# Row sums of the second attention taken from a ones column, scaled per four query tiles on GpSimd, with signs of one item in eight written by ScalarE

## The chip, the cores and the metric

The kernel runs on one core of a Trainium2 chip. The metric is the device time of one execution in microseconds. The kernel before took 1220.84 us in the median of three runs (1219.69 to 1224.03). The engines are called by their jobs here: TensorE multiplies matrices, Vector (DVE in the rows), Scalar (ACT) and GpSimd (POOL) work element by element, and SP issues the transfers. In the rows PE is TensorE and PEld its weight loads.

## The reference, cut to what matters

Four stages follow each other, each a layer normalisation, a block, another layer normalisation and a residual: a causal attention with 16 heads of 64, a mixture of 8 experts, a second attention with 16 heads of 8, and a feed-forward block. The change touches the second attention alone. Its input is 2 batches of 1024 tokens with 128 features:

```python
scores = jnp.einsum('bhsd,bhtd->bhst', q, k) / math.sqrt(float(DH))
mask = jnp.tril(jnp.ones((S, S), dtype=scores.dtype))
scores = scores * mask
scores = jnp.where(scores == 0.0, -jnp.inf, scores)
attn = jax.nn.softmax(scores, axis=-1)
out = jnp.einsum('bhst,bhtd->bhsd', attn, v)
out = out.transpose(0, 2, 1, 3).reshape(B, S, D)
return out @ wo.T
```

Not only the keys behind the query are left out, but every score that is exactly zero. So the mask can't be a fixed table: each score must be compared with zero.

## The kernel before, in words

**Items.** The second attention (`k == 1` in the code) is cut into 256 items. An item is one head and one query tile of 128 tokens against all keys up to it, so its width n is 128, 256, ... 1024, and each width occurs 32 times. Four heads of one query tile form a group (item numbers 4g to 4g+3, called h0 to h3 here). Eight groups form a half: the tiles of four heads of one batch, alternately in rising and in falling width. There are 8 halves and 64 groups. All engines run through a written-out list of steps, one step for each item, and wait for each other by semaphores.

**One item, engine by engine.** TensorE writes the scores into one of two PSUM buffers `pS` (L1256), adds the causal penalty with a small product (L1262), and may write the buffer again once Vector has taken the row maximum of the item two before. Vector makes a penalty `Zb` of -1e30 for scores that are exactly zero (`mask`, L973), then adds it to the scores and takes the row maximum in one custom instruction (`maximum`, L988, which writes `Sm` and `nmax`). Scalar takes the exponential (`exponential`, L742); its `accum_out` also sums each row into `den`, and shows as a second instruction, ACTIVATION_READ_ACCUMULATOR. TensorE transposes the result in pieces of 128 columns (L1295) into three PSUM buffers `pT`, and Scalar copies them to `PT` (`rounds_out`, L722). The transposes of item i are issued in step i+2, so in step j Scalar copies those of item j-2 and then takes the exponential of item j.

**One group.** Four steps behind the group's last item, TensorE multiplies `PT` with the values (`values`, L1218) into `pO`, eight rows for each head, at partitions 0, 32, 64 and 96. The row sums get there by a path of their own: Vector inverts them (`reciprocals`, L955) and repeats each over 32 columns (`spread`, L962, `rdb`), TensorE transposes that beside the product (L1207), Scalar copies it to `rs` (`factors_out`, L698), and Vector multiplies product and factors into `attn1T` (`outputs`, L945). Vector's `reciprocals` stands between mask and maximum of h1, `spread` behind the maximum of h1, and `outputs` between mask and maximum of h0, of a later group each time.

**Around it.** The first 60 steps also carry the second batch's normalisation, projections and rotary products (NORM_STEPS, ROTATE_STEPS, SECOND_BATCH). GpSimd has rotary products there and nothing afterwards. SP gathers the rows of `attn1T` that are in use into `compact` when a half is done (L528). Behind the attention TensorE waits for the last output, multiplies `compact` with the output weights (L1435), and the layer normalisation of the next stage begins, batch 0 first.

Of the kernel before, what the change touches and what calls it, by code (L numbers as in the profile page):

```python
# [50 lines left out]
QUEUED = 4  # L51
NMASK = 3
# [11 lines left out]
C_IDENT, C_CAUSAL, C_UPPER, C_IOTA, C_END = 0, 128, 256, 384, 392  # L64


def constant_table():
# [6 lines left out]
    c[:, C_IOTA:C_IOTA + E] = np.arange(E)  # L74
    return c
# [24 lines left out]
class Attention:  # L100
# [3 lines left out]
    def __init__(self, heads, turns, copies, project):  # L104
# [10 lines left out]
        self.at_step = [[] for _ in range(self.n + 8)]  # L115
        self.copied = {"act": 0, "dve": 0}
# [7 lines left out]
        for step in range(self.n + 8):  # L124
# [27 lines left out]

    def side_copied(self, what, args):
        return self.rounds[self.side(what, args)][2]["act"]

    def group(self, i):
        return i // self.heads

# [36 lines left out]
def build(nc, x, w0, wo0, router_w, router_b, w1, b1, w2, b2, wl1, wo1, fast_bT, w_fc, w_proj, uT, v, gate,  # L195
          consts, rotary, out):
    with ExitStack() as ctx:
# [38 lines left out]
        V1 = at(32, "V1", [P, NT, P])  # L236
        Zb = at(40, "Zb", [P, NMASK, S], BF16)
        Sm = at(46, "Sm", [P, NMASK, S])
        parts1 = at(58, "parts1", [P, PARTS, S], BF16)
# [9 lines left out]
        rdb = at(128, "rdb", [P, 2, P])  # L249
        rs = at(129, "rs", [P, 2, P])  # L250
# [21 lines left out]
        ident = cst[:, C_IDENT:C_IDENT + P]  # L272
        den0 = sb("den0", [P, 2, HPC, ST])
        rden0 = sb("rden0", [P, HPC, ST])
        factorsT = sb("factorsT", [HPC * ST, P])
        den = sb("den", [P, 4, HPG])
        rden = sb("rden", [P, 2, HPG])
# [27 lines left out]
        rsb0 = wq_t[:, :, :].rearrange("p t f -> p (t f)")  # L305

# [34 lines left out]
        names = ["s", "mx", "z", "p", "t", "cp_act", "cp_dve", "rd1", "rd", "o", "rs", "n"]  # L341
        A = [{n: sem(f"a{k}_{n}") for n in names} for k in range(2)]
        proj1, proj1_copied = sem("proj1"), sem("proj1_copied")
        pO_cleared = sem("pO_cleared")
        rope_cos, rope_sin, rope_done, part_a, part_v, part_stored = sem("rope_cos"), sem("rope_sin"), sem("rope_done"), sem("part_a"), sem("part_v"), sem("part_stored")
# [44 lines left out]
        def _(sp):  # L390
# [129 lines left out]
            def gather(half):  # L520
# [4 lines left out]
                sp.wait_ge(A[1]["n"], (half + 1) * ST)  # L525
# [24 lines left out]
        def _(pool):  # L550
# [81 lines left out]


            for b in range(B):
# [7 lines left out]
                for j in banks:  # L642
                    power_of(2, 1, j)
                pool.wait_ge(ld_rot, 32)
                for i in (2 * b, 2 * b + 1):
# [4 lines left out]
                    pool.tensor_tensor(rotated(i, 1), rotated(i, 1), sin[:, :], ALU.mult).then_inc(rope_sin, 1)  # L650
            powers(3)
# [4 lines left out]
        def _(act):  # L656
# [24 lines left out]
            def projected1(j, what, p):  # L681
                if what == 4:
                    return nc.scalar.copy(V1[:, j * TPB:(j + 1) * TPB, :], p)
                return nc.scalar.copy(rotated(j // 2 * 2 + what // 2, what % 2)[:, j % 2 * BANK:(j % 2 + 1) * BANK], p)

            def part(i, j):
                if i == 3 and j == 0:
                    act.wait_ge(part_stored, STORED + 16 * PARTS * PARTS)
                if j == 0:
                    act.wait_ge(rope_done, i + 1)  # L690
# [3 lines left out]

# [799 lines left out]
```

## Time and profile before

| what | value |
|---|---|
| runs | 1219.69, 1220.84, 1224.03 us |
| profiled execution, span | 1218.3 us |
| busy over the span | TensorE 90%, Vector 71%, Scalar 67%, GpSimd 29% |
| the second attention's first mask | starts at 739.80 us |
| its last output | ends at 1161.95 us |

The span runs from the first to the last instruction of the profiled execution; it is the only time that is shown of that execution, and the runs' times have a little more around it. A busy share is a mean over stages that have different limits, so the change has to be read from the second attention's own stretch. Consecutive instructions of one engine can overlap by some tens of nanoseconds, so busy times add up to more than the time that passed; what an instruction costs is read from the distance between the starts of its neighbours in a timeline.

### The profile page before, as it was taken

The page shows a single profiled execution, that of the slowest core. Times are in us where ns is not written, and L with a number is a line of the kernel's source. Part 1 is how long each engine was busy: PE and PEld are TensorE (multiplying, and loading weights), DVE is VectorE, ACT ScalarE, POOL GpSimd, SP SyncE. Part 2 cuts the span into 40 slices and gives each one's busy share as a digit, 9 for nine tenths or more (in the row PEclk, how much of TensorE's full clock was granted, in tenths as well). Part 3 has the DMA queues.
Part 4 walks back from the last instruction along what each step waited for, and adds up shares of the span by engine and source line. Part 5 has one row for each costly group of instructions (what it writes and reads, how often), then busy time and mean ns, then how long its engine had stood idle before and what let it go on. Part 6 is the DMA issues. An engine that isn't in the chain of part 4 may idle for free.

```text
span 1218.3 us, 27937 instructions
## 1 busy us (share of the span) xinstructions
PE 1101.8 (90%) x10106; PEld 835.3 (69%) x10106; DVE 862.1 (71%) x2486; ACT 814.3 (67%) x1915; POOL 349.4 (29%) x345
## 2 busy tenths in 40 slices
PE   5999999999999999999899995988888888888866
PEld 3787878888878788889577663665556556556645
DVE  6655656565656565656423647999999999999964
ACT  3666676667666666750234443998889989989943
POOL 1884645546464545504000302010000000000033
PEclk8999999999999999999699996997999999999989
DMA  6222222222232232200111044022310202100001
GB/s 164 60 70 65 75 62 60 58 77 67 60 75 72 71 77 71 70 20 21 40 35 36 27 142 62 1 41 88 66 30 17 45 2 45 31 16 6 2 5 35
DMA packets 35322, 62.87 MB, mean 52 GB/s; under 512 B 4811, under 2 KB 18147, under 8 KB 35187
## 3 DMA queue, kind: packets, MB, share of 16 engines
q1 hardware_dynamic: 35186, 61.09, 20.7%
q8 instruction: 82, 1.34, 0.4%
q14 instruction: 54, 0.43, 0.1%
HBM read 27.39 MB, written 7.47 MB: 29 GB/s over the span
## 4 chain that ended last, share of the span: by engine, by line
PE 57%; DVE 18%; issue 11%; ACT 6%; POOL 5%; DMA 2%; SPq 1%; ACTq 0%; POOLq 0%; DVEq 0%
PE pT L1295 12%; PE pO L1218 12%; PE pS L1256 10%; DVE Zb L973 9%; PE pS L1362 5%; PE pT L1166 3%; ACT probs L742 3%; DVE Sm L988 3%; PE pT L1375 3%; PE pS L1330 2%; PE pT L1170 2%; ACT PT L722 1%; PE pS L1461 1%; DVE stats L833 1%; POOL Kl L609 1%
## 5 line engine op out<-in xcount | busy, mean ns | idle before, releaser
L1295 PE MATMUL pT<-cst,probs 128*128 128x128 f32 x2304 | 367.1, 286 | 53.7 <-ACT probs L742 50.5
L1295 PEld LDWEIGHTS pT<-cst,probs 128*128 128x128 f32 x2304 | 255.9, 142 | 148.5 <-ACT probs L742 100.1
L742 ACT ACTIVATE probs<-probs,nmax 128x128 f32<-128x128 f32 (+7 forms) x256 | 198.7, 776 | 130.5 <-DVE nmax L983 129.6
L722 ACT COPY PT<-pT 128x512 f32<-128x512 f32 (+3 forms) x576 | 263.8, 481 | 15.5 <-PE pT L1295 14.5
L983 DVE CUSTOM_DVE_ANT_0 probs<-pS,causal_wide 128x128 f32<-128x128 f32 (+7 forms) x256 | 192.2, 751 | 91.4 <-PE pS L1256 83.8
L1218 PE MATMUL pO<-PT,V 128*64 128x128 f32 (+1 forms) x4608 | 233.4, 281 | 1.9 <-DVE attnT L942 1.1
L742 ACT ACTIVATE probs<-Sm,nmax 128x128 f32<-128x128 f32 (+7 forms) x256 | 199.5, 779 | 51.3 <-DVE nmax L988 46.4
L1218 PEld LDWEIGHTS pO<-PT,V 128*64 128x64 f32 (+1 forms) x4608 | 181.2, 114 | 35.5 <-issue 20.1
L973 DVE TENSOR_SCALAR Zb<-pS 128x128 bf16<-128x128 f32 (+7 forms) x256 | 192.7, 753 | 12.8 <-PE pS L1262 12.4
L988 DVE CUSTOM_DVE_ANT_0 Sm<-pS,Zb 128x128 f32<-128x128 f32 (+7 forms) x256 | 193.4, 755 | 4.5
L566 POOL TENSOR_TENSOR rstd<-rstd,power 128x4 f32<-128x4 f32 x32 | 32.6, 1019 | 533.3 <-DVE rstd L840 533.3
L1025 DVE COPY PT<-pT 128x256 f32<-128x256 f32 (+3 forms) x192 | 100.0, 521 | 116.0 <-PE pT L1295 114.7
L1256 PE MATMUL pS<-Kh,Qs 128*128 128x512 f32 (+2 forms) x384 | 158.9, 423 | 5.9 <-DMA Kl<-Kl 5.9
L1256 PE MATMUL pS<-Kl,Qs 128*128 128x512 f32 (+2 forms) x384 | 128.8, 344 | 0.0
L1256 PE MATMUL pS<-KS,QS 72*128 72x512 bf16 (+3 forms) x384 | 108.3, 336 | 16.5 <-DVE nmax L988 8.5
L1256 PEld LDWEIGHTS pS<-Kh,Qs 128*128 128x128 f32 x384 | 73.3, 191 | 26.5 <-issue 20.4
L1256 PEld LDWEIGHTS pS<-Kl,Qs 128*128 128x128 f32 x384 | 73.5, 191 | 20.3 <-issue 14.6
L783 ACT ACTIVATE hT<-pS,b1s 128x512 f32<-128x512 f32 x64 | 43.8, 687 | 61.9 <-PE pS L1362 61.9
L609 POOL TENSOR_TENSOR Kl<-raw,Kh 64x512 fp32r<-64x512 f32 x60 | 76.5, 1275 | 4.8
L609 POOL TENSOR_TENSOR Ql<-raw,Qs 64x512 fp32r<-64x512 f32 x60 | 76.5, 1275 | 4.8
L1122 DVE SCALAR_TENSOR_TENSOR acc<-pT,router,acc 128x128 f32<-128x128 f32 x112 | 31.5, 345 | 63.0 <-PE pT L1375 63.0
L629 POOL TENSOR_TENSOR attnT<-attnT,wq_t 128x1024 f32<-128x1024 f32 x16 | 38.2, 2391 | 117.5 <-DMA wq_t<-factors 116.9
(189 smaller groups left out, 1337.9 us busy)
## 6 DMA issues: line engine op xcount, KB each, us to landing
wq_t<-factors SPq DMA_DIRECT2D x32, 256.0 KB, 4.0
Qs<-Ql SPq DMA_DIRECT2D x30, 256.0 KB, 3.8
Kh<-Kh SPq DMA_DIRECT2D x30, 256.0 KB, 3.6
Kl<-Kl SPq DMA_DIRECT2D x30, 256.0 KB, 4.6
split_q<-parts SPq DMA_DIRECT2D x18, 256.0 KB, 3.5
KS<-split_k SPq DMA_DIRECT2D x24, 192.0 KB
QS<-split_q SPq DMA_DIRECT2D x8, 512.0 KB
w1s<-in_w SPq DMA_DIRECT2D x16, 128.0 KB, 2.3
```

Source lines behind the costliest of these rows:

```text
L609: i = pool.tensor_tensor(low[h], source[rows[h], :], high[h].bitcast(F32), ALU.subtract)
L722: nc.scalar.copy(PT[:, g % 2, h, k0 * P:(k0 + nk) * P], pT[r % TBANKS][:, 0:nk * P])\
L742: nc.scalar.activation(probs[:, i % NPROB, 0:n], src[:, 0:n], ACT.Exp, bias=nmax[:, i % 4:i % 4 + 1], scale=-1.0, accum_out=total).then_in ...
L783: nc.scalar.activation(hT[:, m % 2, f, j * BANK:(j + 1) * BANK], bank[u % 4 if m < E else u % 2], ACT.Gelu, bias=b1s[:, m % E, f:f + 1]).t ...
L973: nc.vector.tensor_scalar(Zb[:, i % NMASK, 0:n], pS[i % 2][:, 0:n], 0.0, MASKED, ALU.is_equal, ALU.mult).then_inc(a["z"], 1)
L983: nc.vector.tensor_tensor_reduce(probs[:, i % NPROB, 0:n], pS[i % 2][:, shift(k, qt):shift(k, qt) + n], causal_wide[:, S - n:S], -1.0, 3e3 ...
L988: nc.vector.tensor_tensor_reduce(Sm[:, i % NMASK, 0:n], pS[i % 2][:, 0:n], Zb[:, i % NMASK, 0:n], -(DH1 ** -0.5), 3e38, ALU.add, ALU.min, ...
L1025: nc.vector.tensor_copy(PT[:, gg % 2, hh, k0 * P:(k0 + nk) * P], pT[r % TBANKS][:, 0:nk * P])\
L1218: m = nc.tensor.matmul(pO[rows, 0:P], v, PT[:, g % 2, h, kt * P:(kt + 1) * P], start=(kt == 0), stop=(kt == qt), skip_group_check=True)
L1256: m = nc.tensor.matmul(pS[i % 2][:, (off + c0) * P:(off + c1) * P], lhs, keys[:, b if k == 0 else half % 2, h, c0 * P:c1 * P], start=(n == 0),
L1295: m = nc.tensor.transpose(pT[r % TBANKS][:, kt * P:(kt + 1) * P], probs[:, item % NPROB, (k0 + kt) * P:(k0 + kt + 1) * P], ident)
L1362: nc.tensor.matmul(bank[u % 4 if m < E else u % 2], w1s[:, m % 2, f * P:(f + 1) * P], xnT[:, j * BANK:(j + 1) * BANK], start=True, stop=Tr ...
```

## The change

The values `V1` get a ninth column of ones for each head, so that the product leaves the row sum in a ninth row beside the eight outputs. The exponential no longer sums (`accum_out` is None). Inverting, spreading, transposing and copying per group go away, and `outputs` becomes a plain copy of product and sums together.

The scaling is done for chunks of four query tiles, 16 in all. In step 16q+22 TensorE picks the sums of chunk q out of `attn1T` by four products with a selecting matrix `sums` (round "D"), and Vector inverts the 128x16 result. GpSimd spreads it to 128x512 (`normalise`). In step 16q+26 TensorE transposes that in four pieces (round "F"), Scalar copies the 128x512 result to SBUF, and GpSimd multiplies the chunk of `attn1T` in place. SP's gathers wait for that multiplication.

For the last head (h3) of every second group, 32 items of 256, Scalar writes the sign of the scores as bf16 into `Zb` (`signs`), one step ahead and in front of the previous item's exponential; Vector then makes the penalty from `Zb` itself instead of from PSUM. Buffers are laid out anew; `spread1` and `factor1` use weights' space that is no longer needed.

```diff
+    def signed(self, i):
+        return i < self.n and self.heads > 2 and self.items[i][3] == self.heads - 1 and self.group(i) % 2 == 0
...
+                for q in range(self.chunks):
+                    if step == min(CHUNK * heads * q + SUMS_AT, self.n + QUEUED + 1):
+                        self.add(step, "D", q, ["dve"])
+                    if step == min(CHUNK * heads * q + FACTORS_AT, self.n + QUEUED + 2):
+                        self.add(step, "F", q, ["act"])
...
-        V1 = at(32, "V1", [P, NT, P])
-        Zb = at(40, "Zb", [P, NMASK, S], BF16)
+        V1 = at(40, "V1", [P, NT, HEADS, DH1 + 1])
+        Zb = [at(kib, f"Zb{n}", [P, S], BF16) for n, kib in enumerate((32, 34, 49))]
...
+            def normalise(q):
...
+                pool.wait_ge(A[1]["cp_dve"], q + 1)
+                if q >= 2:
+                    pool.wait_ge(A[1]["t"], plan.side("F", q - 2) + 1)
+                pool.tensor_copy(
+                    spread1[q % 2].rearrange("p t (h w) -> p t h w", h=HPG),
+                    rden[:, q % 2, :].rearrange("p (t h o) -> p t h o", t=CHUNK, o=1).to_broadcast([P, CHUNK, HPG, P // HPG]))\
+                    .then_inc(sums_spread, 1)
+                values = attn1T[:, b, c, first * P:(first + CHUNK) * P]
+                pool.wait_ge(A[1]["cp_act"], plan.side_copied("F", q))
+                pool.wait_ge(A[1]["n"], CHUNK * (q + 1))
+                pool.tensor_tensor(values, values, factor1[q % 2], ALU.mult).then_inc(normed, 1)
...
+                        if what == "F":
+                            if args >= 2:
+                                act.wait_ge(normed, args - 1)
+                            nc.scalar.copy(factor1[args % 2], pT[r % TBANKS][:, :]).then_inc(a["cp_act"], 1)
+                            continue
...
+                def signs(i):
+
+                    n = (plan.items[i][2] + 1) * P
+                    act.wait_ge(a["s"], i + 1)
+                    if i >= NMASK:
+                        act.wait_ge(a["mx"], i - NMASK + 1)
+                    nc.scalar.activation(Zb[i % NMASK][:, 0:n], pS[i % 2][:, 0:n], ACT.Sign).then_inc(a["sg"], 1)
...
-                            total = den[:, g % 4, h:h + 1]
-                            if g >= 4 and h == 0:
-                                act.wait_ge(a["rd1"], g - 3)
+                            total = None
...
-                for i in range(plan.n + QUEUED + 1):
-                    if k == 1 and plan.ends_group(i - QUEUED):
-                        factors_out(a, plan.group(i - QUEUED))
+                for i in range(plan.n + QUEUED + 3):
...
                         rounds_out(i)
+                        if plan.signed(i + 1):
+                            signs(i + 1)
                         exponential(i)
...
                     n = (plan.items[i][2] + 1) * P
+                    z = Zb[i % NMASK][:, 0:n]
+                    if plan.signed(i):
+                        dve.wait_ge(a["sg"], sum(plan.signed(j) for j in range(i + 1)))
+                        nc.vector.tensor_scalar(z, z, 0.0, MASKED, ALU.is_equal, ALU.mult).then_inc(a["z"], 1)
+                        return
...
+                        if what == "D":
+                            dve.wait_ge(a["t"], r + 1)
+                            if args >= 2:
+                                dve.wait_ge(sums_spread, args - 1)
+                            nc.vector.reciprocal(rden[:, args % 2, :], pT[r % TBANKS][:, 0:CHUNK * HPG]).then_inc(a["cp_dve"], 1)
+                            continue
...
-                if k == 1:
-                    pe.wait_ge(a["rd"], g + 1)
-                    nc.tensor.transpose(pO[:, P:2 * P], rdb[:, g % 2, :], ident)
...
+                            elif what == "D":
+                                c, b, first = plan.chunk(args)
+                                pe.wait_ge(a["n"], CHUNK * (args + 1))
+                                for t in range(CHUNK):
+                                    m = nc.tensor.matmul(pT[r % TBANKS][:, t * HPG:(t + 1) * HPG],
+                                                         attn1T[:, b, c, (first + t) * P:(first + t + 1) * P], sums, start=True, stop=True)
+                            elif what == "F":
+                                pe.wait_ge(sums_spread, args + 1)
+                                for t in range(CHUNK):
+                                    m = nc.tensor.transpose(pT[r % TBANKS][:, t * P:(t + 1) * P], spread1[args % 2][:, t, :], ident)
```

The instruction lists show where this puts the work. First Scalar in the last half's first group, whose items are 1024 wide; before, from the exponential of h1 to that of h3. `PT` is the copied transpose, `rs` the copied factors, and the words in brackets are the semaphores that the instruction waits for.

```order
L742 ACTIVATE probs_57,den<-Sm_69,nmax 128x1024 [waits a1_mx,a1_t]
L722 COPY PT1_75<-pT0 128x512 [waits a1_o,a1_t]
L722 COPY PT1_75<-pT1 128x512 [waits a1_o,a1_t]
L742 ACTIVATE probs_57,den<-Sm_69,nmax 128x1024 [waits a1_mx,a1_t]
L698 COPY rs_82<-pO 128x128 [waits a1_o]
L722 COPY PT1_75<-pT2 128x512 [waits a1_o,a1_t]
L722 COPY PT1_75<-pT0 128x512 [waits a1_o,a1_t]
L742 ACTIVATE probs_57,den<-Sm_69,nmax 128x1024 [waits a1_mx,a1_t]
```

The same place now:

```order
L790 ACTIVATE probs_57<-Sm_71,nmax 128x1024 [waits a1_mx,a1_t]
L764 COPY PT1_77<-pT2 128x512 [waits a1_o,a1_t]
L764 COPY PT1_77<-pT0 128x512 [waits a1_o,a1_t]
L773 ACTIVATE Zb2_70<-pS1 128x1024 [waits a1_mx,a1_s]
L790 ACTIVATE probs_57<-Sm_71,nmax 128x1024 [waits a1_mx,a1_t]
L764 COPY PT1_77<-pT1 128x512 [waits a1_o,a1_t]
L764 COPY PT1_77<-pT2 128x512 [waits a1_o,a1_t]
L790 ACTIVATE probs_57<-Sm_71,nmax 128x1024 [waits a1_mx,a1_t]
```

The copy to `rs` is gone, the exponentials no longer write `den`, and the sign of h3 stands between the copies of h0 and the exponential of h2. Two groups later, where the items are 768 wide, a round "F" falls into the same step (step 16q+26 is h2, and h3 of that group is a signed one); `w2s` is the space of `factor1`:

```order
L790 ACTIVATE probs_57<-Sm_71,nmax 128x768 [waits a1_mx,a1_t]
L764 COPY PT1_77<-pT1 128x512 [waits a1_o,a1_t]
L764 COPY PT1_77<-pT2 128x256 [waits a1_o,a1_t]
L758 COPY w2s<-pT0 128x512 [waits normed,a1_t]
L773 ACTIVATE Zb1_69<-pS1 128x768 [waits a1_mx,a1_s]
L790 ACTIVATE probs_57<-Sm_71,nmax 128x768 [waits a1_mx,a1_t]
```

The factors' copy stands directly ahead of the sign here, as it does for 16 of the 32 signed items.

Next Vector in the first of these groups, before, from the mask of h1 to the maximum of h3 (ISA is the custom maximum; `nmax 128x1` its second instruction):

```order
L973 TENSOR_SCALAR Zb_68<-pS1 128x1024 [waits a1_p,a1_s]
L955 RECIPROCAL rden<-den 128x4 [waits a1_p]
L988 ISA Sm_69,nmax<-pS1,Zb_68 128x1024 [waits a1_z]
L988 ISA nmax 128x1
L962 COPY rdb_81<-rden 128x128 [waits a1_o,a1_rd1]
L973 TENSOR_SCALAR Zb_68<-pS0 128x1024 [waits a1_p,a1_s]
L988 ISA Sm_69,nmax<-pS0,Zb_68 128x1024 [waits a1_z]
L988 ISA nmax 128x1
L973 TENSOR_SCALAR Zb_68<-pS1 128x1024 [waits a1_p,a1_s]
L988 ISA Sm_69,nmax<-pS1,Zb_68 128x1024 [waits a1_z]
```

And now, the same stretch:

```order
L1006 TENSOR_SCALAR Zb0_68<-pS1 128x1024 [waits a1_s]
L1023 ISA Sm_71,nmax<-pS1,Zb0_68 128x1024 [waits a1_z,a1_p]
L1023 ISA nmax 128x1
L1006 TENSOR_SCALAR Zb1_69<-pS0 128x1024 [waits a1_s]
L1023 ISA Sm_71,nmax<-pS0,Zb1_69 128x1024 [waits a1_z,a1_p]
L1023 ISA nmax 128x1
L1003 TENSOR_SCALAR Zb2_70<-Zb2_70 128x1024 [waits a1_sg]
L1023 ISA Sm_71,nmax<-pS1,Zb2_70 128x1024 [waits a1_z,a1_p]
```

The reciprocal and the copy to `rdb` have gone, and the mask of h3 reads and writes `Zb2` and waits for the sign (`a1_sg`) instead of for the scores.

Last TensorE at the end of the attention, before, up to the first product with the output weights (`wo1s`, `compact`):

```order
L1295 MATMUL pT<-cst,probs 128x128 [waits a1_cp_act,a1_p] x3
L1207 MATMUL pO<-cst,rdb 128x128 [waits a1_rd,a1_n]
L1218 MATMUL pO<-PT_75,V_67 8x128 [waits a1_cp_act]
L1218 MATMUL pO<-PT_75,V_67 8x128 x3
L1435 MATMUL pS<-wo1s,compact 128x128 [waits ld_compact0,ld_wo1,a1_n]
```

And now:

```order
L1340 MATMUL pT<-cst,probs 128x128 [waits a1_cp_act,a1_p] x3
L1251 MATMUL pO<-PT_77,V_67 9x128 [waits a1_cp_dve,a1_cp_act,a1_n]
L1251 MATMUL pO<-PT_77,V_67 9x128 x3
L1331 MATMUL pT<-cst,attn1T 128x4 [waits a1_n,a1_cp_act,a1_p]
L1331 MATMUL pT<-cst,attn1T 128x4 x3
L1336 MATMUL pT<-cst,wo0s 128x128 [waits sums_spread,a1_cp_act,a1_p]
L1336 MATMUL pT<-cst,wo0s 128x128 x3
L1480 MATMUL pS<-wo1s,compact 128x128 [waits ld_compact0,ld_wo1,a1_n]
```

Four products for the sums of the last chunk and four transposes of its spread factors stand ahead of the output product, and the transposes wait for GpSimd (`sums_spread`).

## Rows read from the trace of the kernel before

**Rows 1.** Windows of the second attention's end: microseconds, busy time per engine, clock.

```profile
1100.00:1130.00 30.00, 25.51 (x324) 18.44 (x323) 29.79 (x50) 27.65 (x55) 0.00 (x0) 1.00 0.04 6
1130.00:1160.00 30.00, 25.64 (x358) 18.94 (x356) 28.40 (x87) 29.22 (x88) 0.00 (x0) 1.00 0.01 2
```

**Rows 2.** Groups by form, Vector, second attention: count, busy us, mean ns, idle.

```profile
L973 DVE TENSOR_SCALAR Zb<-pS 128x1024 bf16<-128x1024 f32 x32 | 39.0, 1219 | 0.6 <-PE pS L1262 0.6
...
L945 DVE TENSOR_TENSOR attn1T<-pO,rs 128x128 f32<-128x128 f32 x64 | 18.0, 281 | 1.5 <-ACT rs L698 1.5
...
L962 DVE COPY rdb<-rden 128x128 f32<-128x128 f32 x64 | 15.0, 234 | 0.0
...
L973 DVE TENSOR_SCALAR Zb<-pS 128x128 bf16<-128x128 f32 x32 | 9.3, 289 | 8.6 <-PE pS L1262 8.4
```

**Rows 3.** Timeline, Vector, one group of four items: start, duration.

```profile
1111.87 1.22 DVE L973 TENSOR_SCALAR Zb<-pS 128x1024 bf16<-128x1024 f32 x1
1113.01 0.17 DVE L955 RECIPROCAL rden<-den 128x4 f32<-128x4 f32 x1
1113.12 1.22 DVE L988 CUSTOM_DVE_ANT_0 Sm<-pS,Zb 128x1024 f32<-128x1024 f32 x1
...
1114.27 0.22 DVE L962 COPY rdb<-rden 128x128 f32<-128x128 f32 x1
1114.41 1.22 DVE L973 TENSOR_SCALAR Zb<-pS 128x1024 bf16<-128x1024 f32 x1
1115.66 1.22 DVE L988 CUSTOM_DVE_ANT_0 Sm<-pS,Zb 128x1024 f32<-128x1024 f32 x1
...
1116.81 1.22 DVE L973 TENSOR_SCALAR Zb<-pS 128x1024 bf16<-128x1024 f32 x1
```

**Rows 4.** Groups by form, Scalar, second attention.

```profile
L722 ACT COPY PT<-pT 128x512 f32<-128x512 f32 x192 | 107.8, 579 | 1.3 <-PE pT L1295 1.0
...
L742 ACT ACTIVATE probs<-Sm,nmax 128x1024 f32<-128x1024 f32 x32 | 36.8, 1150 | 6.8 <-DVE nmax L988 5.7 <-PE pT L1295 0.6
...
L698 ACT COPY rs<-pO 128x128 f32<-128x128 f32 x64 | 16.1, 251 | 2.3 <-PE pO L1218 2.2
L742 ACT ACTIVATE probs<-Sm,nmax 128x128 f32<-128x128 f32 x32 | 12.9, 404 | 16.1 <-DVE nmax L988 15.7
```

**Rows 5.** Timeline, Scalar, beside the group of rows 3.

```profile
1114.45 1.15 ACT L742 ACTIVATE probs<-Sm,nmax 128x1024 f32<-128x1024 f32 x1 [0.18 <-DVE nmax L988]
1115.50 0.19 ACT L742 ACTIVATION_READ_ACCUMULATOR probs<-Sm,nmax 128x1 f32 x1
1115.60 1.05 ACT L722 COPY PT<-pT 128x512 f32<-128x512 f32 x2
1116.99 1.15 ACT L742 ACTIVATE probs<-Sm,nmax 128x1024 f32<-128x1024 f32 x1 [0.34 <-DVE nmax L988]
```

**Rows 6.** Groups by form, Vector, whole span.

```profile
L942 DVE COPY attnT<-pO 128x128 f32<-128x128 f32 x128 | 35.9, 281 | 0.5 <-PE pO L1218 0.5
...
L1030 DVE CAST identb<-cst 128x128 bf16<-128x128 f32 x1 | 0.2, 220 | 0.0
```

**Rows 7.** Timeline, Vector, the last output of the second attention.

```profile
1161.66 0.29 DVE L945 TENSOR_TENSOR attn1T<-pO,rs 128x128 f32<-128x128 f32 x1 [1.15 <-ACT rs L698]
```

**Rows 8.** Timeline, TensorE, the first instruction behind it.

```profile
1162.01 1.16 PE L1435 MATMUL pS<-wo1s,compact 128*128 128x128 f32 x8 [0.71 <-DVE attn1T L945]
```

**Rows 9.** Page, costliest groups: TensorE's weight loads for the transposes.

```profile
L1295 PEld LDWEIGHTS pT<-cst,probs 128*128 128x128 f32 x2304 | 255.9, 142 | 148.5 <-ACT probs L742 100.1
```

**Rows 10.** Groups by form, GpSimd, whole span.

```profile
L641 POOL TENSOR_TENSOR X<-X,yn 128x512 f32<-128x512 f32 x4 | 5.1, 1272 | 5.9 <-DVE yn L846 5.9
```

**Rows 11.** Timeline, Vector, first batch's rotary products.

```profile
690.59 1.23 DVE L921 TENSOR_TENSOR rot<-rot,cos 128x1024 f32<-128x1024 f32 x1 [1.28 <-ACT rot L684]
694.02 1.75 DVE L921 TENSOR_TENSOR rot<-rot,cos 128x1024 f32<-128x1024 f32 x1 [2.21 <-ACT rot L684]
```

**Rows 12.** Timeline, GpSimd, the same microseconds.

```profile
692.35 2.35 POOL L650 TENSOR_TENSOR rot<-rot,sin 128x1024 f32<-128x1024 f32 x1 [12.18 <-ACT rot L684]
```

More of the change, by code:

```diff
@@ L115, in __init__ @@
         self.at_step = [[] for _ in range(self.n + 8)]
+        self.chunks = 0 if project else len(self.order) // CHUNK
         self.copied = {"act": 0, "dve": 0}
@@ L151, in side, with chunk @@
         return next(r for r, (w, a, _) in enumerate(self.rounds) if (w, a) == (what, args))
+    def chunk(self, q):
+        c, b, _ = self.order[CHUNK * q]
+        first = min(qt for _, _, qt in self.order[CHUNK * q:CHUNK * (q + 1)])
+        return c, b, first
     def side_copied(self, what, args):
@@ L272, in build @@
         ident = cst[:, C_IDENT:C_IDENT + P]
+        sums = cst[:, C_SUMS:C_SUMS + HPG]
         den0 = sb("den0", [P, 2, HPC, ST])
@@ L305, in build @@
         rsb0 = wq_t[:, :, :].rearrange("p t f -> p (t f)")
+        spread1 = [wo0s[:, CHUNK * s:CHUNK * (s + 1), :] for s in range(2)]
+        factor1 = [w1s[:, :, :].rearrange("p s f -> p (s f)"), w2s[:, :, :, :].rearrange("p s c d -> p (s c d)")]
         split_q = nc.dram_tensor("split_q", (HEADS, PARTS, PARTS, DH1, T), BF16, kind="Internal").ap()
@@ L524, in gather @@
                 b, g = divmod(half, G1)
-                sp.wait_ge(A[1]["n"], (half + 1) * ST)
+                sp.wait_ge(normed, (half + 1) * (ST // CHUNK))
                 for h in range(HPG):
@@ L631, in _ @@
             powers(1)
+            def normalise(q):
+                plan = L[1]
+                c, b, first = plan.chunk(q)
+                pool.wait_ge(A[1]["cp_dve"], q + 1)
[9 more added lines that the diff above has]
+                pool.tensor_tensor(values, values, factor1[q % 2], ALU.mult).then_inc(normed, 1)
             for b in range(B):
@@ L643, in _ @@
                     power_of(2, 1, j)
+                if b == 0:
+                    pool.memset(V1[:, :, :, DH1:DH1 + 1], 1.0).then_inc(ones_ready, 1)
+                else:
+                    normalise(0)
                 pool.wait_ge(ld_rot, 32)
@@ L650, in _ @@
                     pool.tensor_tensor(rotated(i, 1), rotated(i, 1), sin[:, :], ALU.mult).then_inc(rope_sin, 1)
+            for q in range(1, L[1].chunks):
+                normalise(q)
             powers(3)
@@ L689, in part @@
                 if j == 0:
-                    act.wait_ge(rope_done, i + 1)
+                    act.wait_ge(rope_done, i + 1 if i < 2 else 4)
                 else:
@@ L986, in maximum @@
                     else:
+                        if i >= NMASK:
+                            dve.wait_ge(a["p"], i - NMASK + 1)
                         dve.wait_ge(a["z"], i + 1)
[L988 removed]
+                        nc.vector.tensor_tensor_reduce(Sm[:, i % NMASK, 0:n], pS[i % 2][:, 0:n], Zb[i % NMASK][:, 0:n],
                                                        -(DH1 ** -0.5), 3e38, ALU.add, ALU.min,
                                                        nmax[:, i % 4:i % 4 + 1]).then_inc(a["mx"], 1)
[L992 removed]
+                for i in range(plan.n + QUEUED + 3):
                     finished = plan.ends_group(i - QUEUED - 1)
[L995 removed]
                     if i < plan.n and k == 1:
@@ L1005, in attention @@
                         maximum(i)
-                    if summed:
-                        spread(plan.group(i - 2))
                     if k == 1 and i in NORM_STEPS:
@@ L1263, in scores @@
                                          start=False, stop=True).then_inc(a["s"], 1)
-                for i in range(plan.n + QUEUED + 1):
+                if k == 1:
+                    pe.wait_ge(ones_ready, 1)
+                for i in range(plan.n + QUEUED + 3):
                     if k == 0 and i % HPC == 0 and i < plan.n:
```

62 lines of the change are left out of this document (20 added, 42 removed).

## Prediction

> **What bounds the kernel now.** The page's first view gives Vector 71% of the span, which says nothing here: the share is a mean over stages, and the change lives in one of them. I went to the windows of that stage. Late in it Vector is busy 29.79 of 30 us, with Scalar at 27.65; where the tiles get narrow, Scalar overtakes it, 29.22 against 28.40 [rows 1]. So wide tiles are bound by Vector and narrow ones by both. Busy sums overlap, so the price of an instruction must come from a timeline. The groups by form give one duration for each width [rows 2, 4], and the two timelines, read side by side, show who waits: Scalar's exponential of h2 waits 0.34 us for Vector's maximum, not the other way round [rows 3, 5]. Scalar has little to spare, and it can't run ahead, because each exponential needs the maximum of its own item.
>
> **What Vector loses.** By busy time a group would save 0.28 + 0.17 + 0.23 us, 43 us in 64 groups. The timeline says otherwise [rows 3]. From mask to maximum it takes 1.25 us with the reciprocal between them (1111.87 to 1113.12) and 1.25 without (1114.41 to 1115.66): it stood in a gap, and taking it away gives nothing. The copy to `rdb` does cost: 1.29 us from maximum to next mask with it (1113.12 to 1114.41), 1.15 without, so 0.14 a group and 64 x 0.14 = 9.0 us. The output stays an instruction between mask and maximum, and a copy out of PSUM takes the same 281 ns as the product did [rows 2, 6]: nothing. The new reciprocal, once per chunk, stands behind a maximum as `rdb` did; I price it the same, 16 x 0.14 = +2.2 us, with zero and twice that as its ends.
>
> **The signed items.** The sign of h3 is issued behind the exponential of h1 and the copies of h0. In one such group [rows 3, 5] that exponential starts at 1114.45, and its main part gives way at 1115.50. Without the second instruction the copies start there and, at 1.05 us for the two, end at 1116.55. The sign reads PSUM as the copies do; these take 251 ns for 128 columns and 579 for 512 [rows 4], 0.854 ns a column, so 1.02 us for 1024 (an estimate from those rows). It ends at 1117.57. Vector, without `rdb`, would start the mask of h3 at 1116.81 - 0.14 = 1116.67. It waits 0.90 us. For that it gets a cheaper mask. From PSUM a mask is 0.156 us plus 1.038 ns a column (289 and 1219 ns [rows 2]). The only row that is near is the cast from 4-byte SBUF data: 220 ns for 128 columns [rows 6], hence 0.50 ns a column. Signs have two bytes; if bytes set that rate, 0.25 ns, and the mask of 1024 takes 0.41 us, 0.81 less. Net 0.09 us lost.
>
> At 128 columns: from one maximum's end to the next Vector needs 0.54 us (two of 0.289, with the 0.03 and -0.07 that the timeline adds at a mask and a maximum). Scalar needs 0.18 to start (1114.27 to 1114.45), 0.30 for the exponential, 0.20 for the copy, 0.25 for the sign: 0.93. The wait is 0.39, the saving 0.10, net 0.29. Each width holds four signed items and both lines are straight, so the mean is 0.19 and 32 of them cost 6.1 us: 20.6 of waits against 14.6 of saved masks. If SBUF helps nothing, 20.6; if only the fixed part were left of each mask (0.60 saved in the mean), 1.4.
>
> **The factors' copy.** In 16 of the 32 the copy of round "F" stands ahead of the sign. Two such copies take 1.05 us [rows 5], so the sign comes 0.5 us later, and nothing covers that, since Vector waits already: 16 x 0.5 = +8.0 us. Elsewhere the exponential queued behind a sign or a copy is late too, but Vector needs it only three items on (`Sm`), so this costs nothing; with two late items in a row it would be the 0.5 again. In the first 60 items three signed ones are covered by Vector's normalisation and rotary work, and three have a projection copy ahead of them as well; I let these cancel.
>
> **Narrow tiles.** For the 96 items up to 384 columns the terms above hold -3.4 for `rdb`, 12 x 0.26 for signs and 8 x 0.5 for factors, +3.7 us. If Scalar bounds them, its own load counts: 0.10 less for the second instruction (1115.50 to 1115.60), 0.06 for a quarter of the copy to `rs`, against 0.36/8 for signs and 0.5/12 for factors: -0.07 an item, -7 us. Vector's 28.40 of 30 puts the truth nearer to the first; a third of the way is -3.6.
>
> **TensorE, GpSimd, SP.** The 64 transposes of factors become 64 others, 64 small products come on top. TensorE waits 100 us for exponentials at its weight loads alone [rows 9], so they are hidden; uncovered, 64 x 0.14 = 9 us. GpSimd has nothing else to do in this stretch. SP's gathers wait for it, but nobody reads `compact` before the end.
>
> **The end.** There the chain is bare. Before, the last output ended at 1161.95 and TensorE went on at 1162.01 [rows 7, 8]. Now eight passes stand between (1.1 us at 142 ns for a weight load [rows 9]), the reciprocal (0.17), the spread (one source instead of the two of a product of that size, 1.27 us [rows 10]; between half of it and all, I take 1.0) and four hand-overs at 0.06. That is 2.5, less 0.3 for the copy to `rs` that the last output no longer waits for: +2.2 us. The last multiplication and gather run beside batch 0's normalisation; bare they would add 1.3 and more.
>
> **Sum.** -9.0 + 2.2 + 6.1 + 8.0 - 3.6 + 2.2 = +5.9 us. Against the profiled span of 1218.3 that is 1224.2. The runs have 2.5 us more in the median, so the time is 1220.84 + 5.9 = 1226.7.
>
> **The rivals.** *GpSimd's multiplication in the way of the new mask.* The trace has one such meeting: a Vector product of two SBUF tiles takes 1.23 us alone and 1.75 when 0.68 us of it fell beside a GpSimd product [rows 11, 12], 0.52 lost, 0.76 of the overlap. A mask from `Zb` begins one sign behind the factors' copy (0.36 to 0.91 us), while the multiplication needs 1.27. Masks of 0.22 to 0.38 us would lose 0.17 to 0.27, 16 x 0.22 = 3.6 us: 1230.3. Against it: the mask has one input, not two. The Trainium skill's "GPSIMD Engine Reference", section "8. Key points", says that the two share their SBUF interfaces, and that Vector instructions in a two-port mode contend as well as those with two SBUF inputs; no row shows the one-input case.
>
> *The mask is no faster out of SBUF.* Then 14.6 us of saving are gone: 1241. Only the 220 ns of the cast speak against it. The Trainium skill's "VectorE: DVE Perf Modes", section "The perf-mode tier table", puts this operation on 2-byte data at four a cycle, 693 ns for 2048 columns, which would be about 0.43 us for 1024 (an estimate), 0.5 us on the sum.
>
> *The waits fill idle time that is there already.* Vector idles 0.2 to 1.6 us in 30 [rows 1], some 13 us in this stage's 422. Half of that taken up gives 1220.4, no change. For it: a stall lets TensorE's late scores catch up. Against: in the wide tiles there is next to no idle time.
>
> *The sign is ready in time: faster.* If Scalar had it done before the maximum of h2 ends, neither wait nor factors' copy would count: -9.0 + 2.2 - 14.6 + 2.2 = -19.2, 1201.6. It decides at a wait of 0.81 us in the widest item; below, each sign pays. Scalar would have to gain 0.9 us, and the 0.34 us that it waited [rows 5] are not enough. Nor can it start earlier, with the exponential of h1 tied to its maximum.
>
> **How the numbers follow.** The forecast has 0.52, with 1221 to 1232 as its own range; the multiplication in the way 0.12; the slow mask 0.08; the filled idle time 0.14; faster 0.14. The range 1212 to 1238 leaves out the slow mask and most of the faster case. A measurement here can tell 0.5%, 6.1 us, from no change, so slower begins at 1226.9: a little under half of the forecast (0.25) and both slow rivals, 0.45. Same gets the rest of the forecast and the filled idle time, 0.40; faster 0.15.
>
> **What would show it.** In the trace after: Vector idle ahead of the 32 masks out of `Zb`, released by Scalar's sign, 0.4 to 0.9 us and 0.5 more in half of them, some 28 us in all; that mask at 0.4 us in the widest item; 1.15 us from maximum to next mask in h1; mask to maximum still 1.25. The output product starts some 2 to 3 us behind the last output. I am wrong if Vector hardly waits for signs, if the new mask is near 1.2 us, or if another idle time shrinks by as much as this one grows.

## The result, and the profile after

The changed kernel takes 1266.32 us (median of 4 runs, 1263.91 to 1269.17) against 1220.26 us of the kernel before in the same comparison: a ratio of 1.0367, 95% interval 1.0338 to 1.0396. It is slower by 46 us. The forecast was 6 us slower, and its range ended at 1238.

The second attention, from its first maximum to its last, grew from 418.7 to 457.8 us. Divided by the width of the items (two timelines laid side by side, 32 items to a width), the growth is 1.5 us at 128 columns, 12.3 at 256, 7.3 at 384, 2.5 at 512, 2.0 at 640, 6.3 at 768, 6.3 at 896 and 1.1 at 1024. The four widths that lost most are the ones whose steps hold the D and F rounds.

These are Vector's groups by form in the changed kernel (count, busy us, mean ns, idle us ahead of them):

```profile
L1023 DVE CUSTOM_DVE_ANT_0 Sm<-pS,Zb 128x1024 f32<-128x1024 f32 x32 | 39.2, 1225 | 3.4
L1006 DVE TENSOR_SCALAR Zb<-pS 128x1024 bf16<-128x1024 f32 x28 | 34.1, 1219 | 0.0
...
L1023 DVE CUSTOM_DVE_ANT_0 Sm<-pS,Zb 128x128 f32<-128x128 f32 x32 | 9.3, 292 | 3.3
...
L1003 DVE TENSOR_SCALAR Zb<-Zb 128x256 bf16<-128x256 bf16 x4 | 4.5, 1113 | 2.5 <-ACT Zb L773 2.5
L1054 DVE RECIPROCAL rden<-pT 128x16 f32<-128x16 f32 x16 | 4.1, 254 | 5.5 <-PE pT L1331 5.5
...
L1003 DVE TENSOR_SCALAR Zb<-Zb 128x384 bf16<-128x384 bf16 x4 | 3.4, 844 | 3.6 <-ACT Zb L773 3.6
L1003 DVE TENSOR_SCALAR Zb<-Zb 128x896 bf16<-128x896 bf16 x4 | 3.0, 754 | 4.8 <-ACT Zb L773 4.8
L1003 DVE TENSOR_SCALAR Zb<-Zb 128x768 bf16<-128x768 bf16 x4 | 2.8, 704 | 3.1 <-ACT Zb L773 3.1
L1003 DVE TENSOR_SCALAR Zb<-Zb 128x1024 bf16<-128x1024 bf16 x4 | 1.7, 427 | 3.1 <-ACT Zb L773 3.1
```

Three things stand out. The maximum (L1023) has 3.3 to 3.4 us of idle time ahead of its 32 instructions at either end of the widths, with no releaser named: about 0.1 us each, alike in every width. The same group before had 0.5 us:

```profile
L988 DVE CUSTOM_DVE_ANT_0 Sm<-pS,Zb 128x1024 f32<-128x1024 f32 x32 | 39.1, 1222 | 0.5
```

The mask made from the sign (L1003) takes 427 ns at 1024 columns, but 1113 at 256: the shorter one is longer. And D's reciprocal waits 5.5 us for TensorE.

The timeline of Vector at 1024 columns shows the first of these, in an item with an output and in one without. It answers to [rows 3]:

```profile
1146.18 1.22 DVE L1006 TENSOR_SCALAR Zb<-pS 128x1024 bf16<-128x1024 f32 x1
1147.32 0.28 DVE L989 COPY attn1T<-pO 128x128 f32<-128x128 f32 x1
1147.54 1.22 DVE L1023 CUSTOM_DVE_ANT_0 Sm<-pS,Zb 128x1024 f32<-128x1024 f32 x1
...
1148.69 1.22 DVE L1006 TENSOR_SCALAR Zb<-pS 128x1024 bf16<-128x1024 f32 x1
1150.06 1.22 DVE L1023 CUSTOM_DVE_ANT_0 Sm<-pS,Zb 128x1024 f32<-128x1024 f32 x1
```

From mask to maximum it is 1.37 us (1148.69 to 1150.06), where [rows 3] have 1.25. The list of waits (total us, times, longest) has what the forecast looked for, and more:

```profile
DVE Zb L1003 <- ACT Zb L773: 21.9, 29, 1.6
DVE Zb L1006 <- PE pS L1295: 12.9, 13, 6.6
DVE rden L1054 <- PE pT L1331: 5.5, 5, 2.0
```

The meeting of GpSimd and Vector in a 256-column item, from the merged timeline:

```profile
974.81 1.27 POOL L667 TENSOR_TENSOR attn1T<-attn1T,w1s 128x512 f32<-128x512 f32 x1 [4.16 <-ACT w1s L758]
...
975.05 1.11 DVE L1003 TENSOR_SCALAR Zb<-Zb 128x256 bf16<-128x256 bf16 x1 [0.76 <-ACT Zb L773]
```

The multiplication ends at 976.08 and the mask at 976.16: Vector gets through only when GpSimd is done. There are 14 such meetings in this trace, at 256, 384, 768 and 896 columns, and in each the mask ends 0.08 to 0.26 us behind the multiplication. The end of the stage, which answers to [rows 7, 8]:

```profile
1202.25 0.29 DVE L989 COPY attn1T<-pO 128x128 f32<-128x128 f32 x1 [1.68 <-PE pO L1251]
...
1202.69 1.84 PE L1331 MATMUL pT<-cst,attn1T 128*128 128x4 f32 x8 [0.50 <-DVE attn1T L989]
1204.57 0.26 DVE L1054 RECIPROCAL rden<-pT 128x16 f32<-128x16 f32 x1 [2.02 <-PE pT L1331]
1204.89 0.61 POOL L660 COPY wo0s<-rden 128x512 f32<-128x512 f32 x1 [8.03 <-DVE rden L1054]
...
1205.64 1.09 PE L1336 MATMUL pT<-cst,wo0s 128*128 128x128 f32 x4 [1.11 <-POOL wo0s L660]
...
1206.52 0.85 PE L1480 MATMUL pS<-wo1s,compact 128*128 128x128 f32 x3
```

The output product starts 3.98 us after the last output's end (1202.54), where it was 0.06. From 1202.25 to 1207.00 the granted clock was 0.50.

### The profile page after: what moved, and what is told of

Same layout as the page of the kernel before. It is cut to its first block, busy times and chain, and to the rows that moved or that the text cites. A ratio compares the mean times of both kernels' runs of the same rounds, so it can differ in the third digit from the quotient of the medians.

```text
span 1262.0 us, 27903 instructions
## 1 busy us (share of the span) xinstructions
PE 1140.8 (90%) x10234; PEld 856.7 (68%) x10234; DVE 852.4 (68%) x2374; ACT 811.1 (64%) x1643; POOL 379.9 (30%) x378
## 4 chain that ended last, share of the span: by engine, by line
PE 50%; issue 31%; POOL 7%; DVE 5%; ACT 3%; DMA 2%; SPq 1%; POOLq 0%; DVEq 0%; ACTq 0%
PE pT L1340 10%; PE pO L1251 10%; PE pS L1289 10%; PE pS L1407 4%; PE pT L1202 4%; PE pT L1420 3%; PE pS L1375 2%; PE pT L1206 2%; POOL attn1T L667 1%; ACT probs L790 1%; PE pS L1506 1%; DVE stats L881 1%; DMA KS<-split_k 1%; POOL Ql L628 1%; POOL Kl L628 1%
## 5 line engine op out<-in xcount | busy, mean ns | idle before, releaser
L1340 PE MATMUL pT<-cst,probs 128*128 128x128 f32 x2304 | 372.4, 289 | 46.0 <-ACT probs L790 40.8
L1340 PEld LDWEIGHTS pT<-cst,probs 128*128 128x128 f32 x2304 | 258.6, 144 | 143.0 <-ACT probs L790 93.9
L1016 DVE CUSTOM_DVE_ANT_0 probs<-pS,causal_wide 128x128 f32<-128x128 f32 (+7 forms) x256 | 192.2, 751 | 91.5 <-PE pS L1289 83.7
L1023 DVE CUSTOM_DVE_ANT_0 Sm<-pS,Zb 128x128 f32<-128x128 f32 (+7 forms) x256 | 194.1, 758 | 28.3 <-ACT probs L790 1.0
L1006 DVE TENSOR_SCALAR Zb<-pS 128x128 bf16<-128x128 f32 (+7 forms) x224 | 168.1, 750 | 13.3 <-PE pS L1295 12.9
L1289 PE MATMUL pS<-KS,QS 72*128 72x512 bf16 (+3 forms) x384 | 113.2, 349 | 28.3 <-DVE nmax L1023 18.2
L660 POOL COPY wo0s<-rden 128x512 f32<-128x512 f32 x16 | 9.8, 611 | 300.8 <-DVE rden L1054 300.8
L1289 PEld LDWEIGHTS pS<-Kl,Qs 128*128 128x128 f32 x384 | 73.2, 191 | 20.3 <-issue 14.6
```

The source lines that it names most:

```text
L1006: nc.vector.tensor_scalar(z, pS[i % 2][:, 0:n], 0.0, MASKED, ALU.is_equal, ALU.mult).then_inc(a["z"], 1)
L1016: nc.vector.tensor_tensor_reduce(probs[:, i % NPROB, 0:n], pS[i % 2][:, shift(k, qt):shift(k, qt) + n], causal_wide[:, S - n:S], -1.0, 3e3 ...
L1023: nc.vector.tensor_tensor_reduce(Sm[:, i % NMASK, 0:n], pS[i % 2][:, 0:n], Zb[i % NMASK][:, 0:n], -(DH1 ** -0.5), 3e38, ALU.add, ALU.min, ...
L1289: m = nc.tensor.matmul(pS[i % 2][:, (off + c0) * P:(off + c1) * P], lhs, keys[:, b if k == 0 else half % 2, h, c0 * P:c1 * P], start=(n == 0),
L1340: m = nc.tensor.transpose(pT[r % TBANKS][:, kt * P:(kt + 1) * P], probs[:, item % NPROB, (k0 + kt) * P:(k0 + kt + 1) * P], ident)
```

## The experiments

Theory A: three costs that lie beside each other, namely the second wait on the maximum, the signs (late, and their masks stretched by GpSimd), and the D and F rounds on TensorE. The rivals hold one of them alone to be the cause, or call a gap only the shadow of another. What a run gave back is told as a difference of medians; the ratios beside them would put some of these pieces 2 to 4 us elsewhere.

**The wait back in the mask.** In `maximum` the wait for the exponential goes, and in `mask`, for items without a sign, it comes back:

```
                     dve.wait_ge(a["s"], i + 1)
+                    if i >= NMASK:
+                        dve.wait_ge(a["p"], i - NMASK + 1)
                     nc.vector.tensor_scalar(z, pS[i % 2][:, 0:n], 0.0, MASKED, ...
```

> The changed kernel, with the wait for the exponential three items back in the mask from PSUM again (a signed item needs none: its sign is issued behind that exponential on Scalar). Theory A, that a second wait on the maximum, which follows its own mask at once, costs about 0.09 us each (the profile of the changed kernel has 28.3 us idle ahead of 256 maxima, the one of before 4.5): about 22 us of the 46 come back, some 1244 us. Rival B, that the 0.09 us are only another place for a gap that the pace of Scalar or TensorE makes anyway: the same gap turns up ahead of the mask, and the time stays within 3 us of 1266.

1249.42 us (1246.04 to 1249.9), ratio 1.0217 [1.0184, 1.0249]: 17 us back. The gap ahead of the maxima is down to 0.8 or 0.9 us for each width. Vector, now earlier, waits 25.5 us for signs where it waited 21.9, and 13.9 for scores where it was 12.9, which is why it isn't 22.

**The same wait moved in the kernel before.**

> The kernel before with one line moved: the wait for the exponential three items back goes from the mask to the maximum. Theory A: 256 times 0.09 us, about 1243 us. Rival B, that the gap is only made elsewhere when the signs and rounds are there: 1220 us as before.

1239.7 us, ratio 1.0144 [1.0111, 1.0178], 18.5 us more, from one moved wait:

```profile
L988 DVE CUSTOM_DVE_ANT_0 Sm<-pS,Zb 128x1024 f32<-128x1024 f32 x32 | 39.2, 1225 | 2.8
```

**The two waits in the other order.**

```
-                        if i >= NMASK:
-                            dve.wait_ge(a["p"], i - NMASK + 1)
                         dve.wait_ge(a["z"], i + 1)
+                        if i >= NMASK:
+                            dve.wait_ge(a["p"], i - NMASK + 1)
```

> The changed kernel with the two waits of the maximum written in the other order: first for its mask, then for the exponential three items back. Theory A1, that what costs 0.09 us is the wait of the mask standing as the later of two: the gap ahead of the maximum goes or shrinks and the time falls towards 1249 us. Theory A2, that any second wait on an instruction that follows its producer at once costs it, whatever the order: the gap stays at 0.1 us and the time within 3 us of 1266.

1247.57 us (1247.31 to 1255.84), ratio 1.0247 [1.0203, 1.0292]: 18.7 us back by the medians, some 15 by the ratios. Both waits are still there, and most of the gap is gone (groups by form):

```profile
L1023 DVE CUSTOM_DVE_ANT_0 Sm<-pS,Zb 128x1024 f32<-128x1024 f32 x32 | 39.1, 1222 | 0.8
...
L1023 DVE CUSTOM_DVE_ANT_0 Sm<-pS,Zb 128x128 f32<-128x128 f32 x32 | 9.3, 289 | 0.9
```

So it is not the number of waits but which one is written first. With the late one (the mask just ahead) written last the gap is 0.1 us, with it written first 0.025, as with one wait alone. Theory A1 had the order right. The Trainium skill's "Perfetto Trace Analysis", section "Identifying Dependency Chains", says that an instruction that waits on several engines may get separate semaphore instructions put ahead of it. No run here shows such an instruction, and what happens between mask and maximum in that 0.1 us stays open.

**Without signs** (`signed` returns `False`).

> The changed kernel without any sign: every mask is made from PSUM. Theory A (waits for the sign 21.9 us in the trace, the mask out of SBUF stretched beside GpSimd by some 8.8 us, against 14.6 us that 32 shorter masks save): about 16 us come back, 1250 us. Rival B, that the loss lies in the D and F rounds on TensorE alone and the signs pay for themselves: 1266 us or up to 15 us more.

1249.48 us, ratio 1.0231 [1.0201, 1.0261]: 16.8 us back, as theory A has it.

**The F round two steps later** (`FACTORS_AT` 28 for 26).

> The changed kernel with the F round two steps later, so that its Scalar copy no longer stands ahead of a sign and GpSimd's multiplication no longer lies beside a mask out of SBUF. Theory A: 16 copies of 0.59 us come off the path of a sign and 16 masks lose their stretch (0.89, 0.59, 0.35 and 0.37 us at four each, 8.8 us together): 1250 to 1258 us. Rival B, that D and F cost through TensorE (its clock and its order): within 3 us of 1266.

1250.65 us, ratio 1.0233 [1.0203, 1.0264], 15.7 us back. Waits for a sign fall from 21.9 to 13.8 us, and the masks at 256, 384, 768 and 896 columns are at 225, 258, 358 and 394 ns. The fall of the waits, 8.1 us, is near the 16 x 0.5 us that the forecast gave to F's copy ahead of a sign; the shorter masks are the stretch beside GpSimd, gone.

**GpSimd's multiplication cut short.** `values[:, 0:16]` for `values`, in the changed kernel.

> The changed kernel with GpSimd's multiplication cut to 16 of its 512 columns (the other columns stay undivided); F's copy on Scalar and all the rest stay where they are. Theory A, that the multiplication of 1.27 us stretches the 16 masks out of SBUF that fall beside it (1113, 844, 704 and 754 ns instead of 225, 258, 358 and 394 where the F round is later) and that Vector's path pays it: 8.2 us less, about 1258 us. Rival B, that the 16 us which the later F round gave back were the copy ahead of the sign, and the stretched mask only uses up a wait: within 3 us of 1266.

1253.39 us (1249.05 to 1254.94), ratio 1.0261 [1.0226, 1.0295]: 12.9 us back, more than the 8.2 expected. The waits for signs stay (3.6 and 2.5 us at 384 and 256 columns), so only the stretch went:

```profile
L1003 DVE TENSOR_SCALAR Zb<-Zb 128x896 bf16<-128x896 bf16 x4 | 1.6, 394 | 4.8 <-ACT Zb L773 4.8
...
L1003 DVE TENSOR_SCALAR Zb<-Zb 128x384 bf16<-128x384 bf16 x4 | 1.0, 259 | 3.6 <-ACT Zb L773 3.6
L1003 DVE TENSOR_SCALAR Zb<-Zb 128x256 bf16<-128x256 bf16 x4 | 0.9, 227 | 2.5 <-ACT Zb L773 2.5
```

In its profile the second attention is 9.0 us shorter, near the 8.7 by which the masks are, and so is the whole span. The other 4 us lie in the spread of the runs: the profiled executions took 1254.94 and 1263.91 us, 9.0 apart, the medians are 12.9 apart.

**Wait in the mask and no signs.** This leaves the ones column alone.

> The changed kernel with the wait for the exponential back in the mask and without signs: the sums from the ones column alone. Theory A, that the two costs stand beside each other (17 us each when taken out alone): 1266 - 17 - 17 = 1232 us, so still some 11 us over before, which is the price of the D and F rounds in the narrow tiles and at the end less what the spreading copies saved. Rival B, that both runs gave back the same 17 us (a Vector engine that is late by either): 1245 to 1249 us.

1234.68 us, ratio 1.0091 [1.0061, 1.0122]. The two 17 us nearly add up (31.6 us together, 33.7 apart), and 13.5 us over before remain by the medians, 11 by the ratio.

**One product instead of four in D**, on top of that run:

```
-                                for t in range(CHUNK):
-                                    m = nc.tensor.matmul(pT[r % TBANKS][:, t * HPG:(t + 1) * HPG],
-                                                         attn1T[:, b, c, (first + t) * P:(first + t + 1) * P], sums, start=True, stop=True)
+                                m = nc.tensor.matmul(pT[r % TBANKS][:, 0:CHUNK * HPG], attn1T[:, b, c, first * P:(first + 1) * P],
+                                                     sums.rearrange("p (o h) -> p o h", o=1).to_broadcast([P, CHUNK, HPG]), start=True, stop=True)
```

> As the run with the wait in the mask and without signs, but each D round multiplies one query tile by the sums' columns and writes its sums for all four, so 2 passes on TensorE instead of 8 (0.3 us instead of 1.2 on the mean); the sums of three tiles in four are left out. Theory C1, that D's passes are what the narrow tiles pay for: 6 to 12 us less than that run. Theory C2, that it is the rounds' waits and their place (a PSUM buffer, Vector's reciprocal behind them, F's copy on Scalar): 0 to 3 us less.

1221.21 us, ratio 0.9997 [0.9974, 1.002]: 13.5 us less. D's busy time on TensorE fell by 12.4 us (17.7 to 5.3), and the time by about as much:

```profile
L1331 PE MATMUL pT<-cst,attn1T 128*128 128x4 f32 x128 | 17.7, 261 | 1.1 <-ACT PT L764 0.6 <-DVE attn1T L989 0.5
```

```profile
L1330 PE MATMUL pT<-cst,attn1T 128*128 128x16 f32 x32 | 5.3, 240 | 1.1 <-ACT PT L764 0.6 <-DVE attn1T L989 0.5
```

The sums of three tiles in four are left out here; the run prices the products alone. Where Vector paid is in the waits, first of the run with four products, then of the run with one:

```profile
DVE Zb L1008 <- PE pS L1295: 22.4, 33, 5.5
...
DVE rden L1054 <- PE pT L1331: 4.7, 5, 2.0
```

```profile
DVE Zb L1008 <- PE pS L1295: 12.0, 19, 5.8
...
DVE rden L1054 <- PE pT L1330: 0.5, 1, 0.5
```

Masks wait 10.4 us less for scores, and the reciprocal 4.2 less for D: 14.6 us. (The profiled execution with one product took 1216.45 us, 4.8 below its median, so a difference of these two profiles comes out above that of the medians.) TensorE does a D ahead of the next item's scores, and Vector has nothing else to do meanwhile. The windows show one narrow stretch (the same 32 items, 384 columns down to 128 and up again, two D rounds in it) in the kernel before, in the changed one, and with four products and one (columns as in [rows 1]):

```profile
1044.00:1077.00 33.00, 27.38 (x322) 18.38 (x323) 31.20 (x119) 30.90 (x107) 0.00 (x0) 1.00 0.23 42
```

```profile
1072.00:1112.00 40.00, 34.62 (x340) 22.15 (x339) 31.89 (x107) 30.62 (x73) 3.76 (x4) 0.87 0.19 34
```

```profile
1051.00:1087.00 36.00, 31.95 (x341) 21.64 (x342) 31.23 (x107) 29.04 (x69) 3.75 (x4) 0.91 0.22 38
...
1067.00:1071.00 4.00, 3.16 (x29) 1.67 (x27) 3.53 (x18) 3.14 (x12) 0.00 (x0) 1.00 0.80 165
...
1075.00:1079.00 4.00, 3.86 (x29) 2.33 (x29) 3.05 (x10) 2.99 (x6) 0.73 (x1) 0.50 0.12 20
```

```profile
1040.00:1073.00 33.00, 28.39 (x330) 18.70 (x331) 31.05 (x108) 29.13 (x70) 3.76 (x4) 1.00 0.23 42
```

With four products the stretch is 36 us, with one 33, as before the change. Part of that is the granted clock: 0.91 against 1.00. It fell to 0.50, the lower of its two levels (1.2 GHz for 2.4), behind the 128-column tiles, in which TensorE was busy 3.16 of 4 us. Over the whole second attention the granted clock was 0.95 before, 0.92 in the changed kernel, 0.93 with four products and 0.96 with one. How much of D's price is the clock was not tried apart.

**D and F moved into the stretches of wide tiles** (a table of steps for 12 of the 16 chunks; four products again, no signs, wait in the mask).

> As the run with the wait in the mask and without signs, but the D and F rounds of 12 of the 16 chunks are moved so that all lie in stretches of wide tiles (640 to 1024 columns), two pairs in a stretch; none is left in a narrow one but the first after the last chunk but one. Theory C, that D and F cost through TensorE in narrow tiles, where Vector and Scalar wait for it (without signs the 256 and 384 column tiles are still 7.6 and 8.2 us over before, of which 1.7 and 1.4 are the second wait): 10 to 13 us less than that run, about 1220 us. Rival D, that a D and F pair costs the same 1 us wherever it stands: 0 to 2 us less.

1223.24 us, ratio 1.0018 [1.0, 1.0037]: 11.4 us less than in the old place, most of the 13.5 that one product had given. The 256 and 384 column items go from 39.4 and 49.0 us to 33.5 and 43.0 (before: 33.9 and 42.9); the 640 column ones, which get D rounds now, from 55.4 to 60.1, less than was saved.

**The sign ahead of the copies**, with F later and the wait in the mask.

```
-                        rounds_out(i)
                         if plan.signed(i + 1):
                             signs(i + 1)
+                        rounds_out(i)
                         exponential(i)
```

> The changed kernel with the wait for the exponential back in the mask, the F round two steps later, and the sign issued ahead of Scalar's copies of its step. Theory A: 1249 (wait in the mask) less 16 (F later) is 1233; the sign ahead of one copy of 0.26 to 0.58 us in 32 places takes off up to another 8 to 15 us of the 22 that masks wait for signs: 1220 to 1230 us. Rival B, that a sign ahead of the copies delays the transposes' buffers and the next values as much as it helps: 1232 to 1238 us.

1229.58 us, ratio 1.0062 [1.0041, 1.0083]. Waits for signs are down to 3.2 us from the 13.8 of the run with F later alone, and the time is at the upper end of theory A's range, only 3.4 us below the 1233 that the expectation worked out for this kernel with its signs behind the copies.

**Everything together**: wait in the mask, rounds in wide tiles, signs first (and, other than in the run without signs, F two steps later in the four chunks that keep their place).

> All three causes taken out at once: the wait for the exponential in the mask, the D and F rounds in the stretches of wide tiles, away from the signs' steps, and the sign ahead of Scalar's copies. Theory A, with the costs beside each other: 1223 us (rounds in wide tiles, no signs) less what signs give where they come in time (32 masks save 14.6 us by the rows, but narrow items are not bound by Vector; without signs 1235, with early signs and F later 1230): 1213 to 1219 us, ahead of the kernel before. Rival B, that signs give nothing beside two pairs of rounds in a stretch: 1222 to 1228 us.

1223.25 us, ratio 1.0012 [0.9994, 1.003]: the same as without signs, so rival B. The signs come in time and still give nothing. Vector's waits, first without signs, then with them:

```profile
DVE Zb L1013 <- PE pS L1300: 15.8, 18, 5.5
```

```profile
DVE Zb L1013 <- PE pS L1300: 22.5, 36, 6.5
DVE Zb L1008 <- ACT Zb L778: 3.6, 11, 0.5
```

All masks together take 179.1 us instead of 192.2, 13.1 saved; 6.7 of it come back as waits for TensorE's scores and 3.6 as waits for signs; where the other 2.8 go is not shown.

**D's reciprocal one step later**, on top.

> As the run with all three causes taken out, with D's reciprocal on Vector one step later, between the mask and the maximum of the next item. Theory C1, that Vector stands behind TensorE's passes there (5.5 us of waits in the changed kernel, 16 places): 2 to 5 us less than that run. Rival, that the PSUM buffer which it holds a step longer stops TensorE's next transposes: the same or up to 4 us more.

1220.95 us, ratio 1.0001 [0.9981, 1.002]. Its waits for D fall from 2.8 to 2.0 us, those of the masks for scores rise from 22.5 to 25.3, and the 2.3 us in the median are within the spread of the runs, so neither expectation is settled. No version was ahead of the kernel before; this one and the one with D on a single tile are level with it, and the other two with the rounds in wide tiles lie within 0.2%.

## Why the prediction was wrong

The direction held, the size did not: +5.9 us were forecast, +46 measured.

- *"mask to maximum still 1.25"*. This step failed, by 18 us. The text asked what the reciprocal's removal frees between mask and maximum, and never priced the line of the diff that moves the wait for the exponential from the one to the other. It took a wait long satisfied as free. It is, on the mask; on the maximum, written ahead of the wait for the mask, it leaves 0.07 us more idle time ahead of each of 256 maxima in the kernel before and 0.09 in the changed one (means). In time that was 18.5 us when moved in the kernel before, 16.9 back when moved to the mask and 18.7 back when the order is swapped.
- *"so they are hidden; uncovered, 64 x 0.14 = 9 us"*. This failed too, by 13.5 us. The wait in [rows 9] is a sum over both attentions and says nothing of the place where D stands: between an item's transposes and the next scores, in narrow tiles where TensorE was busy 27.38 of 33 us. D's four products are eight passes and took 0.95 to 1.84 us, and the granted clock was lower with them. So the step's bound was too low as well: it priced the 64 products at one weight load of 0.14 us each, 0.57 us for a D, and the trace has 128 loads.
- *The signs.* The prices were 6.1 us, 8.0 us for F's copy ahead of a sign, and 3.6 for the rival of GpSimd: 17.7. Taking the signs out gave 16.8. That they are so near is in part luck: the waits for signs were 21.9 us where 28.6 were forecast, the stretch beside GpSimd 8.7 where the rival had 3.6, and the forecast itself held 14.1, without the rival. The mask out of SBUF at 1024 columns came at 427 ns for 0.41 us, which refutes the rival of the slow mask.
- *GpSimd in the way* was put down as a rival with 0.12, and it happened. It cost more than its 3.6: 8.7 us by the rows, 9.0 by the profile of the run without it, 12.9 by its median. The rate of 0.76 of the overlap was near (0.7 to 0.86 in the 14 meetings), but it was applied to the mask's undisturbed length (0.17 to 0.27 us lost). A mask that is held up stays beside the multiplication, and none ended before it: 0.89 us lost at 256 columns. The Trainium skill's "GPSIMD Engine Reference", section "8. Key points", says that Vector instructions in a two-port mode contend with GpSimd as those with two SBUF inputs do. The 1113 against 227 ns of this one-input mask agree with that, though no row names its mode.
- *The end*: 3.9 us from the last output to the output product instead of 2.5, and of the 0.3 us for the copy to `rs` only 0.1 came off (from the last exponential to the last output 1.90 us, before 2.00): +3.8 for +2.2. The sum's eight passes match the four products of D and the four transposes of F, 1.1 us. D alone took 1.84, at the lower clock, and F's transposes 0.88 (1205.64 to 1206.52); the spread was shorter (0.61 for 1.0).
- *What Vector loses* held in its rows: 1.15 us from maximum to next mask, and with the wait in the mask and no signs the 128 and 512 column items, which hold no rounds, fell by 1.7 and 1.4 us, 0.2 a group for the 0.14 forecast. The whole gain does not show in the time: the forecast less its signs is 8.2 us faster than before, but with neither signs nor the moved wait it was 13.5 slower, and with D on a single tile level. The -3.6 for Scalar's lighter load was not tried apart.
- *"The sign is ready in time: faster"*, 1201.6. The trial of it came to 1223. Even then a shorter mask only brings Vector sooner to the next scores, for which it waits.

Put together: 5.9, less 14.1 and plus 16.8 for the signs, plus 18.5 for the wait and 13.5 for D (nearly all that the end cost beyond its price is D, and is held in this), is 40.6 of 46.1 us. Along the runs it is 31.6 us for the wait and the signs together and 13.5 for D, 45.1 in all. The two counts differ because the wait and the signs give less together than apart, and because the 8.2 us of gain that the first one keeps did not come.

## What to carry to other kernels

A wait that is moved is a change of its own even when it never has to wait: look at the instruction it lands on, at whether that follows its producer at once, and, as here, write the wait that comes last in time first. Before work is called hidden under an engine's idle time, read that engine in the window where the work will stand, and ask which instruction is queued behind it. Where GpSimd works on SBUF, keep Vector's short SBUF-to-SBUF instructions out of that microsecond.

## What the hardware did that was not expected

- Two waits on the maximum, a Vector instruction that follows its producer on the same engine, left 0.1 us of idle time ahead of it in one order and 0.025 in the other (means of 32).
- A one-input mask from 2-byte to 2-byte SBUF data took 1113 ns instead of 227 beside a GpSimd product, ending 0.08 us after it; in 14 meetings out of 14 it outlasted the product.
- A float32 product with only 4 output columns is no small thing: two passes each with a full weight load, 0.95 to 1.84 us for four of them.
